# Mixture of heads: padded bias operands, and spread and projection in smaller pieces

### Which function is being tuned?

```python
def _moa(x, gate_w, q_w, q_b, k_w, k_b, v_w, v_b, o_w, o_b, rel_table):
    gates = _topk_gates(x @ gate_w, KA)                       # 2 of 8 heads
    q = (jnp.einsum('bsd,edh->bseh', x, q_w) + q_b) * HD ** (-0.5)
    k = x @ k_w + k_b
    v = x @ v_w + v_b
    scores = jnp.einsum('bqeh,bkh->beqk', q, k)
    rel_s = jnp.einsum('bqeh,rh->beqr', q, rel_table)
    rel_idx = jnp.clip(pos[None, :] - pos[:, None], -MAXP, MAXP) + MAXP
    scores = scores + jnp.take_along_axis(rel_s, rel_idx[None, None], axis=-1)
    p = jax.nn.softmax(scores, axis=-1)
    ctx = jnp.einsum('beqk,bkh->bqeh', p, v)
    out = jnp.einsum('bqeh,ehd,bqe->bqd', ctx, o_w, gates)
    return out + jnp.einsum('bqe,ed->bqd', gates, o_b)
```

### What was edited?

The bias operands get 128 rows instead of 64, the added ones zero: `qb_wide`, `qb_rows`, `ob_rows`, `picks` and `picks_t`. The second spread is made in two halves: the first at the end of VectorE's step, the second early in the next step. `project` is cut from two pieces into four: two stand where the first half stood, the third at the end of the step, the fourth between the scores and the second part of the band in the next step. The turned probabilities wait for `y_ready` ahead of the right bank only. In the orders of the engines: the queries' high part goes ahead of the exponentials, the first part of the band is taken at the end of ScalarE's step, the next tokens' normalisation goes ahead of the maxima, the queries' low part ahead of the second spread, `x_low` to the next step, and the transfer of the masks behind the shifted band and the query rows.

```diff
-        qb_wide = sb("qb_wide", [P, ROW_TILES, 2 * PICKS])
-        qb_rows = sb("qb_rows", [2 * PICKS, ROW_TILES, HD])
-        ob_rows = sb("ob_rows", [2 * PICKS, HALVES, DIM])
+        qb_wide = sb("qb_wide", [P, ROW_TILES, P])
+        qb_rows = sb("qb_rows", [P, ROW_TILES, HD])
+        ob_rows = sb("ob_rows", [P, HALVES, DIM])
...
-        picks = sb("picks", [P, 2, ROW_TILES, EA])
-        picks_t = [sb(f"picks_t{i}", [2 * PICKS, P]) for i in range(5)]
+        picks = sb("picks", [P, P // PICKS, ROW_TILES, EA])
+        picks_t = [sb(f"picks_t{i}", [P, P]) for i in range(5)]
...
-        picks_ps = x_ps[0:2 * PICKS, SEQ:SEQ + P]
+        picks_ps = x_ps[:, SEQ:SEQ + P]
...
@@ sync: steps
                     band_out(t)
-                if has(t + 1):
-                    masks_in(t + 1)
                 if has(t):
                     shifted_band(t)
                 if has(t + 2):
                     rows_out(t + 2, 0)
                     rows_out(t + 2, 1)
+                if has(t + 1):
+                    masks_in(t + 1)
...
@@ gpsimd
+            pool.memset(picks[:, :, :, :], 0.0).then_inc(s["cleared"], 1)
...
                     weigh(t - 1)
+                if has(t + 2):
+                    x_low(t + 2)
...
-                if has(t + 3):
-                    x_low(t + 3)
...
@@ scalar: steps
                 if has(t):
-                    band_left(t, 0)
                     band_left(t, 1)
...
-                if has(t):
-                    exponentials(t, 0)
                 if has(t + 1):
                     queries_high(t + 1)
                 if has(t):
+                    exponentials(t, 0)
                     exponentials(t, 1)
+                if has(t + 1):
+                    band_left(t + 1, 0)
...
@@ vector
-            def spread_second(b):
-                dve.wait_ge(s["first_spread"], b + 1)
-                dve.copy_predicated(spread[b % 2][:, :, :, :], masks[b % 3][:, :, 1, :, :].bitcast(U16),
-                                    context_ps[:, :, 1, :].unsqueeze(2).broadcast_to([P, HALVES, EA, P])).then_inc(s["spread_ready"], 1)
+            def spread_second(b, h):
+                if h == 0:
+                    dve.wait_ge(s["first_spread"], b + 1)
+                ins = dve.copy_predicated(spread[b % 2][:, h, :, :], masks[b % 3][:, h, 1, :, :].bitcast(U16),
+                                          context_ps[:, h, 1, :].unsqueeze(1).broadcast_to([P, EA, P]))
+                if h == 1:
+                    ins.then_inc(s["spread_ready"], 1)
...
                     factors(t - 1)
+                if has(t):
+                    band_right(t, 0)
+                if has(t - 2):
+                    spread_second(t - 2, 1)
                 if has(t - 3):
                     add_to_y(t - 3)
-                if has(t):
-                    band_right(t, 0)
...
                     share(t + 2)
+                if has(t + 3) and t > -3:
+                    norm_out(t + 3)
                 if has(t):
                     maxima(t)
-                if has(t + 3) and t > -3:
-                    norm_out(t + 3)
-                if has(t - 1):
-                    spread_second(t - 1)
                 if has(t + 1):
                     queries_low(t + 1)
+                if has(t - 1):
+                    spread_second(t - 1, 0)
...
@@ tensor
                 after(pe, s["spread_ready"], b)
-                after(pe, s["y_ready"], b - 1)
                 for h, ps in enumerate((left_ps, right_ps)):
+                    if h == 1:
+                        after(pe, s["y_ready"], b - 1)
...
-            def project(b, h):
-                if h == 0:
+            def project(b, quarter):
+                h, first = quarter // 2, quarter % 2 == 0
+                if quarter == 0:
...
-                pe.matmul(out, picks_t[b % 5][:, :], ob_rows[:, h, :], start=True, stop=False)
-                for e in range(EA):
+                if first:
+                    pe.matmul(out, picks_t[b % 5][:, :], ob_rows[:, h, :], start=True, stop=False)
+                for e in range(0, EA // 2) if first else range(EA // 2, EA):
...
                     scores(t)
+                if has(t - 3):
+                    project(t - 3, 3)
+                if has(t):
                     near(t, 1)
...
                     project(t - 2, 0)
+                    project(t - 2, 1)
...
-                    project(t - 2, 1)
+                    project(t - 2, 2)
```

More of the change, by code:

```diff
@@ L849, in _ @@
             sp.wait_ge(loaded, loads)
-            sp.wait_ge(s["cleared"], 6)
+            sp.wait_ge(s["cleared"], 7)
             for h in range(HALVES):
@@ L1047, in _ @@
                     act.wait_ge(s["qb_turned"], 1)
-                    act.activation(qb_rows[:, :, :].rearrange("r i d -> r (i d)"), right_ps[0:2 * PICKS, :], ACT.Copy).then_inc(s["qb_ready"], 1)
+                    act.activation(qb_rows[:, :, :].rearrange("r i d -> r (i d)"), right_ps[:, :], ACT.Copy).then_inc(s["qb_ready"], 1)
         @block.vector
@@ L1162, in _ @@
                                   ALU.add).then_inc(s["rel_ready"], 1)
-            dve.wait_ge(s["cleared"], 2)
+            dve.wait_ge(s["cleared"], 3)
             dve.tensor_copy(row_base[:, :], row_base_in[:, :, :].rearrange("p h k -> p (h k)")).then_inc(s["row_base_ready"], 1)
@@ L1308, in project @@
                 out = right_ps[:, h * P:(h + 1) * P]
-                pe.matmul(out, picks_t[b % 5][:, :], ob_rows[:, h, :], start=True, stop=False)
-                for e in range(EA):
+                if first:
+                    pe.matmul(out, picks_t[b % 5][:, :], ob_rows[:, h, :], start=True, stop=False)
+                for e in range(0, EA // 2) if first else range(EA // 2, EA):
                     mm = pe.matmul(out, spread[b % 2][:, h, e, :], w["o_w"][:, e * DIM:(e + 1) * DIM], start=False, stop=(e == EA - 1))
-                if h == HALVES - 1:
+                if quarter == 3:
                     mm.then_inc(s["out_done"], 1)
@@ L1317, in _ @@
             for i in range(ROW_TILES):
-                mm = pe.transpose(right_ps[0:2 * PICKS, i * P:(i + 1) * P], qb_wide[:, i, :], ident[:, :])
+                mm = pe.transpose(right_ps[:, i * P:(i + 1) * P], qb_wide[:, i, :], ident[:, :])
             mm.then_inc(s["qb_turned"], 1)
```

### Where does the old version spend its time?

How to read it: one execution, slowest core, us unless ns; L and a number is a source line. 1 busy time by engine, 2 the same in 40 slices (tenths; PEclk the granted TensorE clock), 3 DMA queues, 4 the chain that set the end, 5 groups by cost and what they waited for, 6 DMA issues and landing times. The chain is left out here.

```text
span 1433.9 us, 29033 instructions
## 1 busy us (share of the span) xinstructions
PE 1165.7 (81%) x10121; PEld 852.6 (59%) x10121; DVE 782.0 (55%) x2238; ACT 660.2 (46%) x1396; POOL 518.8 (36%) x672
## 2 busy tenths in 40 slices
PE   3999999967899999974999959999999311099990
PEld 2555555545788878754888835555555311099990
DVE  3566666533566666543656445666653323077773
ACT  2466666644555555421433325556555311066650
POOL 3423322014555555313333033323310255635551
PEclk9999999978899999987999957999999555599995
DMA  4643343105455545506930032332330001122226
GB/s 144 211 151 123 129 152 135 53 2 181 155 170 169 163 160 167 171 24 209 335 96 1 1 125 107 134 126 105 128 134 3 10 32 34 53 74 74 70 57 187
DMA packets 96927, 163.31 MB, mean 114 GB/s; under 512 B 10616, under 2 KB 69184, under 8 KB 90320
## 3 DMA queue, kind: packets, MB, share of 16 engines
q1 hardware_dynamic: 86608, 141.60, 29.9%
q0 software_dynamic: 8672, 19.07, 4.5%
q10 hardware_dynamic: 1504, 0.79, 0.2%
HBM read 81.88 MB, written 79.00 MB: 112 GB/s over the span
## 5 line engine op out<-in xcount | busy, mean ns | idle before, releaser
L384 DVE TENSOR_REDUCE a_seg_max<-a_ring 128x6 f32<-128x768 f32 (+1 forms) x256 | 219.6, 858 | 141.5 <-PE a_ring L531 141.5
L328 ACT ACTIVATE a_probs<-a_ring 128x768 f32<-128x768 f32 (+1 forms) x256 | 183.6, 728 | 154.4 <-PE a_ring L541 154.4
L265 POOL TENSOR_TENSOR a_qk_rows<-a_qk,a_qk_rows 128x256 fp32r<-128x256 f32 x64 | 45.4, 731 | 318.8 <-ACT a_qk_rows L301 318.8
L531 PE MATMUL a_ring<-a_strips 31*128 31x256 f32 x1024 | 138.3, 349 | 5.0 <-DMA a_strips<-strip_scratch 5.0
L541 PE MATMUL a_ring<-a_strips 32*128 32x256 f32 x1024 | 130.3, 332 | 1.6 <-DMA a_strips<-a_neg_max_t 1.6
L561 PE MATMUL a_o_ps<-a_probs,a_v_aug 128*32 128x128 f32 (+2 forms) x2048 | 127.0, 320 | 0.9 <-ACT a_o_t L334 0.8
L531 PEld LDWEIGHTS a_ring<-a_strips 31*128 31x128 f32 x1024 | 82.3, 197 | 69.2 <-issue 61.9
L504 PE MATMUL a_ring<-a_mask_s,ident_bf 128*128 128x256 bf16 (+1 forms) x512 | 111.0, 301 | 1.0 <-ACT a_xt L290 1.0
L513 PE MATMUL a_ring<-a_mask_t,ident_bf 128*128 128x256 bf16 (+1 forms) x512 | 104.4, 286 | 8.7 <-DVE a_seg_max L384 7.9
L1884 POOL DMA_INDIRECT returned<-ffn_y_rows,ffn_back_index x78 | 74.8, 960 | 81.6 <-DVE ffn_y_rows L2071 69.4
L912 POOL DMA_INDIRECT moa_q_pick<-query_rows,moa_q_index x64 | 63.5, 993 | 100.1 <-issue 91.5
(11 more groups left out here) (335 smaller groups left out, 3000.1 us busy)
## 6 DMA issues: line engine op xcount, KB each, us to landing
a_strips<-strip_scratch SPq DMA_DIRECT2D x32, 1024.0 KB, 4.8
strip_scratch<-a_qk_rows SPq DMA_DIRECT2D x96, 256.0 KB, 2.8
slots<-blank SPq DMA_DIRECT2D x8, 2210.0 KB, 20.8
query_rows<-moa_q_rows SPq DMA_DIRECT2D x32, 512.0 KB, 3.4
moa_masks<-mask_scratch SPq DMA_DIRECT2D x16, 1024.0 KB, 6.0
moa_band_in<-band_scratch SPq DMA_DIRECT2D x32, 192.0 KB, 3.0
ffn_slot_in<-slots SPq DMA_DIRECT2D x39, 130.0 KB, 2.2
band_scratch<-moa_band SPq DMA_DIRECT2D x16, 256.0 KB, 4.1
```

The source lines that it names most:

```text
L328: act.activation(probs[u % 2][:, lo:lo + 2, :], ring[slot_of["t", u, half]][:, :, cfg.t_at:cfg.t_at + W], ACT.Exp, scale=scale).then_inc(p ...
L384: dve.tensor_reduce(seg_max[:, lo:lo + 2, u % GROUPS, :], src, mybir.AxisListType.X, ALU.max, negate=True).then_inc(s_reduced, 1)
L531: mm = pe.matmul(s_ps[:, j, (1 - late) * SEQ:(2 - late) * SEQ], rows[:, 0, late * P:(late + 1) * P], rows[:, 1, :], start=False, stop=(lat ...
```

### What were the times without the change?

| | |
|---|---|
| time, median of 3 runs | 1432.1 us (1429.4 to 1439.83) |
| the profiled execution | 1435.71 us, its span 1433.9 us |
| TensorE busy in the span | 1165.7 us (81%) |
| VectorE, ScalarE, GpSimd busy | 782.0, 660.2, 518.8 us |
| 400 to 600 us (mixture of heads): TensorE busy in each 40 us | 40.00, 39.65, 39.50, 40.00, 40.00 us |
| VectorE in the same stretches | 26.01, 26.33, 27.44, 26.59, 26.54 us |
| granted TensorE clock there | 1.00 |

### What was expected?

The prediction took TensorE's issuing time as the limit: 14 x 1.9 to 16 x 1.7 us gives 27 us, 29 us with a little from gaps ahead of shape changes, hence 1403 us, between 1393 and 1419.

### Did it help?

Change in run time: -2.3%.

The kernel takes 1400.1 us (1393.3 to 1401.6, 4 runs) against 1432.7 us before: a ratio of 0.9767, with a 95% interval of 0.9742 to 0.9792. The profiled span went from 1433.9 to 1399.7 us.

What follows compares the result with a forecast made beforehand.

Steps and rivals of the forecast that it cites:

- The cost of changing shape: Query turn and projection bias on TensorE: alternating 64 and 128 contraction rows makes pairs slow; padding saves 1.9 us a step.
- What bounds the stage: Mixture of heads: TensorE's issuing time is the limit, as it waits only 6.2 us in 320 us of the trace.
- the 0.35 us that the weighted probabilities had to spare: Weighted probabilities ready at 511.86, their turn begun at 512.21: only 0.35 us spare for the moved work to keep TensorE fed.
- What frees the second loop: Band's return without the masks' transfer ahead of it: named as set against the engines' new order, given no size.
- The cutting of spread and projection: Half the second spread sits early in the next step; project's last quarter gives back about 0.9 us of cover before probabilities turn.
- the 0.2 us allowed for new waits: Every step of the stage: 0.2 us set aside for new waits, leaving 1.7 us a step.
- The sum: About 16 steps at 1.7 us, less two not bound by TensorE: 27 us, 29 us with gaps ahead of shape changes.
- The sum's main term: Eight query-turn pairs at 0.19 us and two bias pairs at 0.18 us saved on TensorE: 1.9 us a step.

### Why the time came out as predicted, and what the prediction missed

The main cause, shown: two parts together are enough for the gain of 32.6 us (1432.7 to 1400.1), the bias operands padded to 128 rows and the masks' transfer issued behind the band's return. These two alone gave 1402.4 us against 1433.3 us for the kernel before, a ratio of 0.9773 with an interval of 0.9740 to 0.9805; the whole change has 0.9767. Padding alone gave 1430.8 us; all that was moved, without padding, 1428.1 us.

**The cost of changing shape: held.** The prediction took the slow pairs of the query turn and of the projection's bias (0.42 and 0.41 us against 0.226 us for pairs in a row) as the price of alternating between 64 and 128 contraction rows, 1.9 us a step. After, both take 0.21 to 0.22 us. That it is the change and not the 64 rows was shown by a kernel that kept 64 rows and made the four bias products ahead of the four turns: eight 64-row passes took 1.08 us, eight 128-row passes 1.00 us, the turn 2.08 us instead of 3.3 us. The Trainium skill has a rule that fits, in "TensorEngine Tiling (Array Packing)", section "Key Properties": "Changing tiling mode (not just tile) drains the TensorE". These traces agree with such a cost: each pair with a new shape ahead of it took 0.2 us more; that the engine drains, no row here shows.

**What bounds the stage: missed.** The prediction said that TensorE's issue time is what counts, since it hardly waited, and that the rest of the change only moves work. With the old order the padding brought 2.9 us by the medians (1430.8 against 1433.7 us), not the 27 or more that the sum gave it: pairs fell to 0.22 us, and between 340 and 620 us TensorE waited 24.5 us for the normalised tokens and 13.3 us for the queries' low part, where it had waited 2.5 and 6.2 us before. A second loop lay right behind TensorE and was about as long as a step: with the passes shortened and nothing moved a step still took 18.5 us, against 17.95 to 18.92 us, 18.2 on the mean, before. In it the band goes to DRAM and back, VectorE finds the maxima, then normalises tokens, spreads and rounds the queries, and only then can the next band be made. A busy TensorE showed that it was a limit, not that it was the only one. The trace of before had the sign, in the waits of VectorE from 340 to 600 us:

```profile
DVE moa_score_ps L1131 <- DMA moa_band_in<-band_scratch: 25.7, 14, 3.3
```

VectorE waited for the band's return 14 times, in every step of that stretch, and right behind that wait stood what TensorE needs next. The prediction looked instead at the 0.35 us that the weighted probabilities had to spare; that chain was not the one. They had 0.86 us to spare after the change.

**What frees the second loop: named, and not priced.** The prediction mentioned that the band would return without the masks' transfer ahead of it, as something to set against the new order of the other engines. It is the one move that, with the padding, brought the whole gain. With the masks' 1 MB out of its way the band went out in 3.0 us instead of 4.0 and came back in 2.6 us instead of 3.7, which is 2.1 us off that loop; the step fell from 18.5 to 15.99 us. It is not the only way: with the masks left in place, taking tokens and queries out from behind maxima and spread cuts the same loop at another place, and with the padding that got about three fifths of the gain (1413.4 us).

**The cutting of spread and projection: no gain that can be measured over padding and the masks' move.** Padding with the masks last had steps of 15.99 us, the changed kernel 16.29 us; their times are 1402.4 and 1400.1 us, with intervals that overlap. With the queries ahead of the exponentials the changed kernel has a wait of its own, the scores for the exponentials, 3.8 us in 15 steps: 0.25 us a step, close to the 0.2 us allowed for new waits. The pieces may pay for the other moves. With padding, the masks last and the queries first, but spread and projection whole, the kernel took 1404.8 us (1402.4 to 1407.1, against 1393.3 to 1401.6 for the changed kernel), and TensorE waited 0.8 us a step for VectorE's part of the band and the weighted probabilities, which it does not in the changed kernel. The intervals of the two ratios overlap, and some smaller moves differ as well, so this is not shown.

**The sum.** 1403 us was forecast and 1400.1 us came. The sum's main term held once the second loop was out of the way: ten steps in the middle of the stage fell from 18.18 to 16.29 us, 1.9 us each, against 1.7 us summed. That makes 18.9 us. Another 10.6 us came in the three steps ahead of these, at the start of the stage, which took 56.3 us before and 45.7 us after. The sum counted 14 to 16 steps as alike, so it had at most 5.7 us for these three. Before, TensorE waited for the second loop there (2.5 us for tokens and 4.3 us for the queries' low part between 330 and 400 us; after, 2.9 us for the low part alone). From 370 to 390 us, with waits of 0.81 and 2.37 us in it, its granted clock was 0.87 and 0.78, a mix of its levels of 1.2 and 2.4 GHz, against 1.00 after. How the 10.6 us divide between waits, passes and clock was not measured. So the number came out partly by luck: the moved work did take the second loop out of the way, which the prediction assumed and did not show, and a third of the gain came from steps that the sum did not look at by themselves.

### What carries over to other kernels?

Put passes of one shape together on TensorE, or pad the small operand with zeros to the shape of its neighbours: each pair of passes with another shape ahead of it took 0.4 us instead of 0.2. Before a saving on the busiest engine is booked, look for the loop right behind it: an engine that waits in every step for a transfer, and then does what the busiest engine needs next, has to be shortened in the same change. Issue a large transfer that is needed late behind the small ones on which a loop waits.

### What did the hardware show beyond that?

The cost of a change of shape falls on the passes around it and not on those of the smaller shape: the 128-row pairs of the query turn took 0.42 us, as the 64-row ones did, and 64-row passes among themselves ran at 1.08 us for eight. The 1 MB transfer of the masks, issued 0.46 us behind the 256 KB of the band (457.16 and 457.62 us in the kernel before), slowed the transfer ahead of it: with padding in both, the band took 4.0 us to land, and 3.0 us once the masks came later. With the queries first as well, it took the same 4.0 and 3.0 us.
